# Turning and spreading the token weights of the first expert mixture in a two-block MetaFormer kernel

## The chip, the cores and the metric

The kernel runs on the 8 cores of one Trainium2 chip. Each core works on one image of the batch, from its own inputs, and the cores don't exchange anything. The metric is the device time of one execution in microseconds (us), taken on the slowest core.

## The reference, cut to what matters

An image is 128 channels by 256 pixels. Two blocks follow each other, each a token mixer and a mixture of experts with a residual connection: deformable attention and mixture 1, then a channel attention and mixture 2. A mixture sees each pixel as a token of 128 channels and has 8 experts with 512 hidden units. Mixture 1 is this:

```
logits = x_flat @ gate_w.T                       # 256 tokens, 8 experts
vals, idx = top_k(logits, 2)
w = softmax(vals)                                # two weights per token
comb = zeros(256, 8); comb[token, idx] += w      # the token weights
for e in range(8):
    h = gelu(x_flat @ w1[e].T + b1[e])
    y = h @ w2[e].T + b2[e]
    out += comb[:, e:e+1] * y                    # token weight e scales the expert's output
```

Every expert is computed for every token; the token weights, mostly zeros, do the choosing.

## The kernel before, in words

On chip the activations lie with channels on the 128 partitions and the 256 pixels along the free dimension. A product in full precision is made of three products in the rounded 32-bit type: each operand is split into a rounded part and the rest, and rounded by rounded, rounded by rest and rest by rounded are summed in PSUM. For weights the rounded part (`wh`) is made by ScalarE (L600) or by a casting DMA (L1002), the rest (`wl`) by GpSimd (L997) or VectorE (L738). For hidden values ScalarE or VectorE rounds (`hh`, L685 and L932) and VectorE takes the rest (`hl`, L934). `wl` of mixture 2's last expert is written near the end of the program only.

A mixture's 32 hidden tiles (8 experts, 4 tiles of 128 hidden units) are worked in 17 units: 15 of two tiles, two of one. For a unit TensorE makes the first layer (L453 to L455, `hidden`), ScalarE the Gelu in place in PSUM (L676), then comes the rounding, VectorE takes the rest (`split`), and TensorE makes the second layer (L512, L513, L516, `output`), where the third product waits for the rest. TensorE runs the first layers four units ahead (`LEAD`). After an expert's second layer VectorE multiplies its output with the token weight (`weigh`, L948), and GpSimd adds that to the sum (L1022). The last terms are added on VectorE (L965) and TensorE (L422, L425), which turn the result to tokens for the next block.

The order of work on each engine is written out by hand: every engine has one queue, and semaphores tie the queues together. Constants such as `SPREAD_AT` and `CB_AT` say after which unit a step stands in TensorE's and in ScalarE's queue.

The token weights of mixture 1 are made on VectorE between the rests of units 0 and 1 (`share_two`): `comb` is [128 tokens, 2 halves, 8 experts] (L902), and its semaphore `comb_done` releases GpSimd's weight rests and TensorE's spreads. For weighing, row e of the weights has to stand on all 128 channels. `token_weights(i)` on TensorE does this for two experts: four transposes in plain 32-bit, each of a column of `comb` broadcast to 128 by 128 (L546), into one of the banks pA and pB. ScalarE copies that bank to `cb` (L670; the first such copy is behind unit 3's Gelu and a weight piece), and weighing reads it. There are four spreads in mixture 1, two after unit 1's second layer, one after unit 4's and one after unit 6's. In mixture 2 only one spread is made so; the other rows go through DRAM.

Of the kernel before, what the change touches and what calls it, by code (L numbers as in the profile page):

```python
# [14 lines left out]
F32 = mybir.dt.float32  # L15
F32R = mybir.dt.float32r
BF16 = mybir.dt.bfloat16
U32 = mybir.dt.uint32
ALU = mybir.AluOpType
# [3 lines left out]
P = 128  # L23
CORES, SIDE = 8, 16
PIX = SIDE * SIDE
TT = PIX // P
# [4 lines left out]
E, HID = 8, 512  # L31
J = HID // P
# [48 lines left out]

SPREAD_AT = ([1, 1, 4, 6], [1])
CB_AT = ([3, 5, 7, 9], [3])
TURNED_AT = 1
ROW_PARTS = ((2, 5), (5, E))
WEIGH_AFTER = 3
# [18 lines left out]
def metaformer(nc, x, xt, params, weights_in, out):  # L105
    ctx = ExitStack()
    with ctx:
        def sb(name, shape, dt=F32):
            return ctx.enter_context(nc.sbuf_tensor(name, shape, dt))
# [4 lines left out]
        def sem(name):  # L114
            return ctx.enter_context(nc.semaphore(name))

        def flat(a):
            return a.rearrange("p a b -> p (a b)")
# [3 lines left out]
        def col(name):  # L122
            return par[:, COL[name][0]:COL[name][1]]
# [9 lines left out]
        wl = [sb(f"wl{l}", [P, E, 2 * J, P], F32R) for l in range(2)]  # L133
# [15 lines left out]
        xn = sb("xn", [P, TT, P])  # L149
# [44 lines left out]
        up = sb("up", [P, TT, E])  # L194
# [5 lines left out]
        both = sb("both", [P, TT, E])  # L200
        den = sb("den", [P, TT])
        rden = sb("rden", [P, TT])
        comb = sb("comb", [P, TT, E])


        hh = sb("hh", [P, H_RING, 2 * PIX], F32R)
# [46 lines left out]
        gate_mm, shift_done, ex_done, down_done, comb_done = (sem("gate_mm"), sem("shift_done"), sem("ex_done"),  # L253
                                                              sem("down_done"), sem("comb_done"))
        cb_mm, cb_sb = sem("cb_mm"), sem("cb_sb")
        comb_t_mm, comb_t_sb, rows_out = sem("comb_t_mm"), sem("comb_t_sb"), sem("rows_out")
        rows_in = [sem(f"rows_in{i}") for i in range(len(ROW_PARTS))]
        h_mm, gelu_done, hi_act, hi_dve, lo_done = (sem("h_mm"), sem("gelu_done"), sem("hi_act"), sem("hi_dve"),
                                                    sem("lo_done"))
# [3 lines left out]
        group, ident = col("group"), col("ident")  # L263
# [5 lines left out]
        def tile(a, t):  # L269
            return a[:, t * P:(t + 1) * P]  # L270
# [30 lines left out]
        def unit_bank(u):  # L301

            return (pH[u % H_BANKS] if len(UNIT[u]) == 2 else (pA, pB)[u - UNITS + 2])[:, 0:len(UNIT[u]) * PIX]
# [32 lines left out]
        def _(pe):  # L336
            mm, transpose = nc.tensor.matmul, nc.tensor.transpose
# [114 lines left out]
            def three(bank, hi, lo, mh, ml, first, last):  # L452
                mm(bank, hi, mh, start=first, stop=False)  # L453
                mm(bank, lo, mh, start=False, stop=False)  # L454
                return mm(bank, hi, ml, start=False, stop=last)  # L455

            def experts(n):


                bank, other = ((pA, pB), (pB, pA))[n]  # L460
# [3 lines left out]
                def piece_ready(i):  # L464
                    pe.wait_ge(*split_off(i))

                def hidden(u, piece=None):

                    e = UNIT[u][0] // J
                    if UNIT[u][0] % J == 0:  # L470
                        piece_ready(2 * (n * E + e))

                    if u == 3:
                        pe.wait_ge(resid_done, n + 1)
                    if u == UNITS - 2:
                        pe.wait_ge(cb_sb, E // 2 + n)
                        if n == 1:
                            pe.wait_ge(comb_t_sb, 1)  # L480
                    parts = [(unit_bank(u)[:, i * PIX:(i + 1) * PIX], wh[n][:, e, t % J, :], wl[n][:, e, t % J, :])
                             for i, t in enumerate(UNIT[u])]
                    if u == 0:

                        for i, (part, hi, lo) in enumerate(parts):
                            mm(part, hi, xh[:], start=i == 0, stop=False, skip_group_check=True)
                            mm(part, lo, xh[:], start=False, stop=False, skip_group_check=True)
                        pe.wait_ge(x_lo, n + 1)
                        for part, hi, lo in parts:
                            last = mm(part, hi, xl[:], start=False, stop=True, skip_group_check=True)  # L490
                    else:
                        for i, (part, hi, lo) in enumerate(parts):
                            if i == 1 and piece is not None:
                                piece_ready(piece)
                            last = three(part, hi, lo, xh[:], xl[:], True, True)
                    last.then_inc(h_mm, 1)
# [40 lines left out]
                def token_weights(i):  # L537


                    pe.wait_ge(comb_done, n + 1)  # L540
                    if i >= 2:
                        pe.wait_ge(cb_sb, n * E // 2 + i - 1)
                    to = (bank, other)[i % 2]
                    for e in range(2 * i, 2 * i + 2):
                        for t in range(TT):
                            last = transpose(tile(to, e % 2 * TT + t), comb[:, t, e:e + 1].to_broadcast([P, P]), ident)  # L546
                    last.then_inc(cb_mm, 1)

                def turned_weights():

# [10 lines left out]
                for k in range(UNITS):  # L561
                    output(k)
                    if k + LEAD < UNITS - 2:
                        hidden(k + LEAD, second_piece(k + 1))
                    if k == TAIL_AT:
                        hidden(UNITS - 2)
                        hidden(UNITS - 1)
                    if n == 1 and k == TURNED_AT:
                        turned_weights()
                    for i, at in enumerate(SPREAD_AT[n]):  # L570
                        if at == k:
                            token_weights(i)
# [8 lines left out]
        def _(act):  # L581
# [76 lines left out]
            def experts(n):  # L658
# [28 lines left out]
                for k in range(UNITS):  # L687
# [12 lines left out]
                    if n == 0 and k < len(HI_PIECES["gelu"]):  # L700
                        weights_hi(HI_PIECES["gelu"][k])
                    if n == 1 and k == CB_AT[n][0]:
                        act.wait_ge(comb_t_mm, 1)
                        fn(comb_t[:], other[0:E, 0:PIX], ACT.Copy).then_inc(comb_t_sb, 1)
                    for i, at in enumerate(CB_AT[n]):
                        if at == k:
# [14 lines left out]
        def _(dve):  # L721
            tt, ts, stt, red = (nc.vector.tensor_tensor, nc.vector.tensor_scalar, nc.vector.scalar_tensor_tensor,
                                nc.vector.tensor_reduce)
# [3 lines left out]
            def link(ins):  # L727

                steps[0] += 1
                ins.then_inc(dve_step, 1)  # L730
                dve.wait_ge(dve_step, steps[0])
# [28 lines left out]
            def attention():  # L760
                nc.vector.memset(bns[:, :, :, 6:9], 0.0).then_inc(eps_clear, 1)
                dve.wait_ge(eps_clear, 1)
                for m, eps in enumerate(LN_EPS):
                    last = nc.vector.memset(bns[:, m, :, 8:9], eps * P)
# [7 lines left out]
                for a in range(2):  # L772
                    last = ts(off_mask[:, a], group, col("w_off2")[:, a:a + 1], None, ALU.mult)
# [16 lines left out]
                for t in range(TT):  # L790
                    last = stt(dist[:, 1 + t].rearrange("p (g s) -> p g s", s=POS),
                               th[:, 1].rearrange("p (g s) -> p g s", s=POS), OFFSET_SCALE * PIX_SCALE,
                               spread(col("far_x")[:, t * POS:(t + 1) * POS], 1, HEADS), ALU.mult, ALU.add)
# [39 lines left out]
                normalise(1, x1t)  # L833
                dve.wait_ge(par_in, 16)
                gates = par[:, COL["gate0"][0]:COL["gate1"][1]].rearrange("p (l e) -> p l e", l=2)
                link(nc.vector.tensor_copy(gate_parts[:, :, 0], gates))
                tt(gate_parts[:, :, 1], gates, gate_parts[:, :, 0].bitcast(F32), ALU.subtract).then_inc(dve_const, 1)
                weights_lo(LO_PIECES["norm1"])
# [20 lines left out]
            def experts(n):  # L859
                bank, other = ((pA, pB), (pB, pA))[n]  # L860
# [33 lines left out]
                def share_two():  # L894

                    link(mark())
                    tt(both[:], is1[:], is2[:], ALU.add)
                    link(tt(is1[:], is1[:], is2[:], ALU.subtract))
                    dve.wait_ge(ex_done, 1)
                    ts(both[:], both[:], 0.5, None, ALU.mult)  # L900
                    link(tt(up[:], is1[:], ex[:, :, 0:1].to_broadcast([P, TT, E]), ALU.mult))
                    stt(comb[:], up[:], 0.5, both[:], ALU.mult, ALU.add).then_inc(comb_done, 1)  # L902

                def share_all():

# [46 lines left out]
                for k in range(UNITS):  # L952
                    split(k)
                    if k == 0:
                        (share_two, share_all)[n]()
                    if k == 1 and n == 1:
                        share_all_ends()
                    if WEIGH_AFTER <= k < UNITS - 2 and (k - WEIGH_AFTER) % 2 == 0:
                        weigh((k - WEIGH_AFTER) // 2)
# [148 lines left out]
```

## Time and profile before

| | us |
|---|---|
| median of 3 runs | 85.75 (85.75 to 85.81) |
| the profiled execution | 85.67 |
| its span, slowest core | 83.9 (all cores: 83.4 to 83.9) |
| TensorE busy | 76.5 |
| VectorE busy | 60.8 |
| ScalarE busy | 59.8 |
| GpSimd busy | 52.9 |

The times and the trace are of one core, the slowest; a busy time is the sum over its instructions, and times in a timeline count from the span's first instruction. The profiled execution's own time is 1.8 us longer than its span. The granted clock of TensorE is 1.00 in every stretch shown, which is the 2.4 GHz level. Mixture 1 lies between about 21 and 46 us, mixture 2 between 56 and 81.

### The profile page before, as it was taken

How to read it: one execution, taken by the hardware profiler on the slowest of the kernel's cores; microseconds unless marked ns; L12 is line 12 of the kernel's file. 1: busy time of each engine (PE TensorE's matmuls, PEld its weight loads, DVE VectorE, ACT ScalarE, POOL GpSimd, SP SyncE). 2: the span in 40 equal slices, each digit the busy share in tenths (PEclk: the TensorE clock that was granted, in tenths of full speed). 3: DMA queues.
4: the chain of work that ended last, by engine and by line, in shares of the span. 5: the costliest groups of instructions: out<-in, count | busy, mean ns of one | idle time of the engine just before them, and what ended most of it. 6: DMA issues, size and time to landing. Idle time of an engine off the chain costs nothing.

```text
span 83.9 us, 1678 instructions; the slowest of 8 cores (83.4 to 83.9 us)
## 1 busy us (share of the span) xinstructions
PE 76.5 (91%) x541; PEld 63.4 (76%) x541; DVE 60.8 (72%) x177; ACT 59.8 (71%) x140; POOL 52.9 (63%) x61
## 2 busy tenths in 40 slices
PE   5997988899999999999999987989999999999940
PEld 2355457254999999999998744639999999999930
DVE  1244658877996846669998767547898995999980
ACT  4243998596999999999999035536969987696700
POOL 1030020579949899999967098892049999996300
PEclk9999999999999999999999999999999999999999
DMA  1479999999999999999999972610000382000001
GB/s 20 117 164 300 322 238 334 268 336 252 334 309 299 295 303 332 324 328 340 346 309 311 299 274 98 213 45 0 0 0 8 86 198 99 0 0 0 0 0 63
DMA packets 4920, 15.86 MB, mean 189 GB/s; under 512 B 552, under 2 KB 1200, under 8 KB 4912
## 3 DMA queue, kind: packets, MB, share of 16 engines
q1 hardware_dynamic: 3040, 9.58, 37.9%
q0 software_dynamic: 1584, 5.77, 23.2%
q10 hardware_dynamic: 288, 0.41, 2.1%
q8 instruction: 4, 0.07, 0.3%
q14 instruction: 4, 0.03, 0.1%
HBM read 15.62 MB, written 0.14 MB: 188 GB/s over the span
## 4 chain that ended last, share of the span: by engine, by line
PE 38%; POOL 24%; issue 18%; DVE 12%; DMA 3%; ACT 1%; POOLq 0%; DVEq 0%; ACTq 0%
POOL wl L997 13%; POOL wh L1002 6%; PE pY L516 5%; PE pY L512 5%; PE pY L513 4%; PE pH L453 4%; PE pH L455 4%; PE pH L454 4%; POOL rstd L1007 3%; DMA xt_in<-in_xt 3%; PE pH L342 2%; POOL acc L1022 2%; DVE bns L745 1%; PE pA L368 1%; PE pY L358 1%
## 5 line engine op out<-in xcount | busy, mean ns | idle before, releaser
L997 POOL TENSOR_TENSOR wl<-raw,wh 128x512 fp32r<-128x512 f32 x27 | 34.1, 1283 | 7.1 <-DVE comb L922 4.8
L676 ACT ACTIVATE pH<-pH,par 128x256 f32<-128x256 f32 x60 | 24.1, 452 | 3.4 <-PE pH L455 2.2
L934 DVE TENSOR_TENSOR hl<-pH,hh 128x512 fp32r<-128x512 f32 x30 | 20.4, 688 | 4.9 <-ACT hh L685 4.4
L512 PE MATMUL pY<-hh,wh 128*128 128x256 f32 x64 | 18.3, 286 | 0.0
L516 PE MATMUL pY<-hl,wh 128*128 128x256 f32 x64 | 18.2, 285 | 0.0
L513 PE MATMUL pY<-hh,wl 128*128 128x256 f32 x64 | 17.9, 280 | 0.0
L342 PE MATMUL pH<-idle 128*128 128x512 bf16 x57 | 16.5, 421 | 0.9 <-DVE idle L977 0.9
L453 PE MATMUL pH<-xh,wh 128*128 128x256 f32 x56 | 15.9, 284 | 0.0
L455 PE MATMUL pH<-xl,wh 128*128 128x256 f32 x56 | 15.8, 282 | 0.0
L454 PE MATMUL pH<-xh,wl 128*128 128x256 f32 x56 | 15.8, 282 | 0.0
L685 ACT ACTIVATE hh<-pH 128x512 fp32r<-128x512 f32 x19 | 11.4, 600 | 1.6
L516 PEld LDWEIGHTS pY<-hl,wh 128*128 128x128 f32 x64 | 12.1, 188 | 0.2
L513 PEld LDWEIGHTS pY<-hh,wl 128*128 128x128 f32 x64 | 12.1, 189 | 0.0
L512 PEld LDWEIGHTS pY<-hh,wh 128*128 128x128 f32 x64 | 12.1, 189 | 0.0
L342 PEld LDWEIGHTS pH<-idle 128*128 128x128 bf16 x57 | 6.3, 113 | 6.2 <-issue 1.9
L453 PEld LDWEIGHTS pH<-xh,wh 128*128 128x128 f32 x56 | 10.6, 189 | 0.0
L454 PEld LDWEIGHTS pH<-xh,wl 128*128 128x128 f32 x56 | 10.6, 189 | 0.0
L455 PEld LDWEIGHTS pH<-xl,wh 128*128 128x128 f32 x56 | 10.6, 189 | 0.0
L1022 POOL TENSOR_TENSOR acc<-acc,prod 128x256 f32<-128x256 f32 x10 | 7.3, 735 | 2.3 <-DVE prod L948 2.0
L1002 POOL DMA_DIRECT2D wh<-in_weights x11 | 6.1, 584 | 3.5 <-DVE att L822 3.5
L932 DVE CAST hh<-pH 128x512 fp32r<-128x512 f32 x11 | 7.5, 683 | 0.8 <-ACT pH L676 0.7
L948 DVE SCALAR_TENSOR_TENSOR prod<-pY,par,cb 128x256 f32<-128x256 f32 x15 | 7.2, 477 | 1.1 <-PE pY L516 1.0
(225 smaller groups left out, 112.2 us busy)
## 6 DMA issues: line engine op xcount, KB each, us to landing
raw<-in_weights SPq DMA_DIRECT2D x16, 512.0 KB, 9.4
wh<-in_weights POOLq DMA_DIRECT2D x11, 512.0 KB, 15.3
cb<-comb_rows SPq DMA_DIRECT2D x2, 384.0 KB, 5.5
par<-in_params ACTq DMA_DIRECT2D x1, 249.5 KB, 5.7
par<-in_params ACTq DMA_DIRECT2D x1, 152.0 KB, 3.0
xt_in<-in_xt SPq DMA_DIRECT2D x1, 128.0 KB, 2.8
x_c<-in_x SPq DMA_DIRECT2D x1, 128.0 KB, 5.6
out<-x_moe SPq DMA_DIRECT2D x1, 128.0 KB, 1.9
```

The source lines that it names most:

```text
L342: mm(pH[1][:], idle[:].to_broadcast([P, P]), idle[:].to_broadcast([P, 4 * P]), start=True, stop=True)
L453: mm(bank, hi, mh, start=first, stop=False)
L454: mm(bank, lo, mh, start=False, stop=False)
L455: return mm(bank, hi, ml, start=False, stop=last)
L512: mm(y, hi, ring(hh, K)[:, part], start=j == 0, stop=False)
L513: mm(y, lo, ring(hh, K)[:, part], start=False, stop=False)
L516: last = mm(y, hi, ring(hl, K)[:, part], start=False, stop=j == J - 1)
L676: last = fn(one, one, ACT.Gelu, bias=col(f"b1_{n}")[:, t:t + 1])
L685: fn(ring(hh, K), unit_bank(u), ACT.Copy).then_inc(hi_act, 1)
L934: tt(ring(hl, K), unit, ring(hh, K).bitcast(F32), ALU.subtract).then_inc(lo_done, 1)
L997: tt(w_rows(wl, i), raw_rows(i), w_rows(wh, i).bitcast(F32), ALU.subtract).then_inc(w_lo["pool"], 1)
L1002: nc.gpsimd.dma_start(flat(wh[e // E][:, e % E]), weights_in[e // E, e % E])\
```

## The change

For mixture 1 the 16 transposes of broadcast columns are replaced. VectorE makes the token weights twice, rounded (`comb_hi`) and in full, and writes the rounded part and the rest as 16 columns for each half of the tokens into the tile `xn`, whose other columns hold old values. TensorE turns the two 128 by 128 tiles of `xn` once (`turned_parts`, after unit 0's second layer) into the bank `other`. VectorE copies the 128 by 256 result to `comb_rows` in the rounded type, behind the rest of unit 2; `comb_rows` lies in the still unwritten end of mixture 2's `wl`. A spread is then one product per expert: the stationary operand is a column of `pick`, broadcast to 128 by 128, with ones in rows e and 8 + e, the moving operand is `comb_rows`. The product so adds rounded part and rest of expert e for all 256 tokens. `pick` is made once, before mixture 1. The order of the spreads and their copies by ScalarE are as before; mixture 2 is as before.

```
+PARTS_AT = 0
+ROWS_COPY_AT = 2
...
+        comb_hi = sb("comb_hi", [P, TT, E], F32R)
+        comb_rows = flat(wl[1][:, E - 1, 2 * J - TT:2 * J])
+        pick = sb("pick", [P, E], F32R)
...
                 def token_weights(i):
-                    pe.wait_ge(comb_done, n + 1)
+                    if n == 0:
+                        pe.wait_ge(comb_rows_sb, 1)
+                    else:
+                        pe.wait_ge(comb_done, 2)
                     if i >= 2:
                         pe.wait_ge(cb_sb, n * E // 2 + i - 1)
                     to = (bank, other)[i % 2]
+                    if n == 0:
+                        for e in range(2 * i, 2 * i + 2):
+                            last = mm(to[:, e % 2 * PIX:(e % 2 + 1) * PIX], pick[:, e:e + 1].to_broadcast([P, P]),
+                                      comb_rows[:], start=True, stop=True)
+                        last.then_inc(cb_mm, 1)
+                        return
                     for e in range(2 * i, 2 * i + 2):
                         for t in range(TT):
                             last = transpose(tile(to, e % 2 * TT + t), comb[:, t, e:e + 1].to_broadcast([P, P]), ident)
                     last.then_inc(cb_mm, 1)
+                def turned_parts():
+                    pe.wait_ge(comb_done, 1)
+                    for t in range(TT):
+                        last = transpose(tile(other, t), xn[:, t], ident)
+                    last.then_inc(comb_rows_mm, 1)
...
+                    if n == 0 and k == PARTS_AT:
+                        turned_parts()
...
+                tt(pick[:], ident[:, 0:E], ident[:, E:2 * E], ALU.add)
                 link(nc.vector.tensor_copy(gate_parts[:, :, 0], gates))
...
                     link(tt(up[:], is1[:], ex[:, :, 0:1].to_broadcast([P, TT, E]), ALU.mult))
-                    stt(comb[:], up[:], 0.5, both[:], ALU.mult, ALU.add).then_inc(comb_done, 1)
+                    stt(comb_hi[:], up[:], 0.5, both[:], ALU.mult, ALU.add)
+                    link(stt(comb[:], up[:], 0.5, both[:], ALU.mult, ALU.add))
+                    nc.vector.tensor_copy(xn[:, :, 0:E], comb_hi[:].bitcast(F32))
+                    tt(xn[:, :, E:2 * E], comb[:], comb_hi[:].bitcast(F32), ALU.subtract).then_inc(comb_done, 1)
...
                     split(k)
                     if k == 0:
                         (share_two, share_all)[n]()
+                    if n == 0 and k == ROWS_COPY_AT:
+                        dve.wait_ge(comb_rows_mm, 1)
+                        nc.vector.tensor_copy(comb_rows[:], other[:, 0:PIX]).then_inc(comb_rows_sb, 1)
```

## Rows read from the trace of the kernel before

**Rows 1.** The page's chain that ended last, shares of the span by engine.

```profile
PE 38%; POOL 24%; issue 18%; DVE 12%; DMA 3%; ACT 1%; POOLq 0%; DVEq 0%; ACTq 0%
```

**Rows 2.** Busy time by stretch: stretch, length, then busy us (instructions) of each engine.

```profile
core 7: us, PE busy (x) PEld busy (x) DVE busy (x) ACT busy (x) POOL busy (x), PEclk, DMA share, GB/s
26.00:46.00 20.00, 20.00 (x170) 19.88 (x170) 15.10 (x27) 19.17 (x45) 18.68 (x18) 1.00 1.06 319
```

**Rows 3.** ScalarE's timeline in mixture 1: start, length, instruction, idle time before.

```profile
26.56 0.81 ACT L676 ACTIVATE pH<-pH,par 128x256 f32<-128x256 f32 x2
27.27 0.64 ACT L600 ACTIVATE wh<-raw 128x512 fp32r<-128x512 f32 x1
27.80 0.61 ACT L670 ACTIVATE cb<-pA 128x512 f32<-128x512 f32 x1
...
39.59 0.81 ACT L676 ACTIVATE pH<-pH,par 128x256 f32<-128x256 f32 x2
40.47 0.81 ACT L676 ACTIVATE pH<-pH,par 128x256 f32<-128x256 f32 x2
```

**Rows 4.** TensorE's timeline around the first two spreads.

```profile
25.59 0.28 PE L512 MATMUL pY<-hh,wh 128*128 128x256 f32 x1
25.71 0.28 PE L513 MATMUL pY<-hh,wl 128*128 128x256 f32 x1
25.86 0.38 PE L516 MATMUL pY<-hl,wh 128*128 128x256 f32 x1
...
27.14 0.60 PE L546 MATMUL pA<-par,comb 128*128 128x128 f32 x4
27.58 0.60 PE L546 MATMUL pB<-par,comb 128*128 128x128 f32 x4
```

**Rows 5.** VectorE's timeline around the token weights.

```profile
24.24 0.17 DVE L892 TENSOR_TENSOR is<-par,top_at 128x16 f32<-128x16 f32 x1
24.45 0.18 DVE L897 TENSOR_TENSOR both<-is 128x16 f32<-128x16 f32 x1
...
25.03 0.17 DVE L902 SCALAR_TENSOR_TENSOR comb<-up,both 128x16 f32<-128x16 f32 x1
25.12 0.69 DVE L934 TENSOR_TENSOR hl<-pH,hh 128x512 fp32r<-128x512 f32 x1
26.18 0.69 DVE L934 TENSOR_TENSOR hl<-pH,hh 128x512 fp32r<-128x512 f32 x1 [0.37 <-ACT hh L685]
...
28.12 0.69 DVE L934 TENSOR_TENSOR hl<-pH,hh 128x512 fp32r<-128x512 f32 x1
28.73 0.47 DVE L948 SCALAR_TENSOR_TENSOR prod<-pY,par,cb 128x256 f32<-128x256 f32 x1
```

**Rows 6.** VectorE's timeline in the second half of mixture 1.

```profile
36.45 0.69 DVE L934 TENSOR_TENSOR hl<-pH,hh 128x512 fp32r<-128x512 f32 x1 [0.80 <-ACT hh L685]
...
39.59 1.29 DVE L934 TENSOR_TENSOR hl<-pH,hh 128x512 fp32r<-128x512 f32 x2
...
44.50 0.42 DVE L934 TENSOR_TENSOR hl<-pA,hh 128x256 fp32r<-128x256 f32 x1 [0.32 <-ACT hh L685]
...
45.68 0.43 DVE L965 TENSOR_TENSOR acc<-acc,prod 128x256 f32<-128x256 f32 x1
```

**Rows 7.** TensorE's timeline at units 13 (first layer) and 10 (second layer).

```profile
40.15 0.28 PE L455 MATMUL pH<-xl,wh 128*128 128x256 f32 x1
...
40.50 0.28 PE L516 MATMUL pY<-hl,wh 128*128 128x256 f32 x1
```

**Rows 8.** TensorE's timeline after mixture 1.

```profile
46.25 0.46 PE L422 MATMUL pA<-par,acc 128*128 128x128 f32 x2 [0.17 <-DVE acc L965]
```

**Rows 9.** GpSimd's timeline in mixture 1.

```profile
25.29 3.78 POOL L997 TENSOR_TENSOR wl<-raw,wh 128x512 fp32r<-128x512 f32 x3 [1.19 <-DVE comb L902]
29.29 0.74 POOL L1022 TENSOR_TENSOR acc<-resid,prod 128x256 f32<-128x256 f32 x1 [0.22 <-DVE prod L948]
...
43.66 0.74 POOL L1022 TENSOR_TENSOR acc<-acc,prod 128x256 f32<-128x256 f32 x1 [0.69 <-DVE prod L948]
```

**Rows 10.** Groups by line: busy us, mean ns of one, idle us before.

```profile
L862 DVE TENSOR_TENSOR xl<-pA,xh 128x256 fp32r<-128x256 f32 x1 | 0.4, 424 | 0.1
```

More of the change, by code:

```diff
@@ L256, in metaformer @@
         comb_t_mm, comb_t_sb, rows_out = sem("comb_t_mm"), sem("comb_t_sb"), sem("rows_out")
+        comb_rows_mm, comb_rows_sb = sem("comb_rows_mm"), sem("comb_rows_done")
         rows_in = [sem(f"rows_in{i}") for i in range(len(ROW_PARTS))]
```

## The prediction, made before the change was run

> **What bounds the kernel now.** The order of reading is: the chain of waits, one table of busy time for the stretch that the change lies in, and then the timelines of ScalarE, TensorE, VectorE and GpSimd in that stretch. The chain gives TensorE 38%, GpSimd 24% and "issue" 18% [rows 1]; GpSimd's share is its own queue of weight rests, and it doesn't tell what ends mixture 1. The table does: from 26 to 46 us TensorE is busy 20.00 of 20.00 us, ScalarE 19.17, GpSimd 18.68, VectorE 15.10 [rows 2]. Two engines are full at once, so a microsecond saved on one of them need not show. Which of the two sets the end is read at the end itself. TensorE's first product after mixture 1 (L422, at 46.25) waits for VectorE's sum L965 [rows 8]; L965 stands in VectorE's queue behind the rests of the last two units, and these wait for ScalarE (0.32 us "<-ACT hh", at 44.50) [rows 6]. So the end of mixture 1 is the end of ScalarE's queue.
>
> ScalarE runs that queue without a gap: unit 3's Gelu at 26.56, a weight piece 0.71 later, the first spread (call it cb0) 0.53 after that [rows 3]. It waits for TensorE at one later place that matters: between units 12 and 13 the step is 0.88 us (39.59 to 40.47) where such a Gelu pair takes 0.71, a wait of about 0.16 [rows 3]; the releaser is unit 13's last first-layer product, at 40.15 + 0.28 = 40.43 [rows 7]. That 0.16 us is all that a faster TensorE can hand to ScalarE there. The reverse also holds: a delay put on ScalarE before 39.6 us shows at the end only by what exceeds 0.16.
>
> **The change part by part.** (1) The shares on VectorE. Before, the last step (L902) starts at 25.03 and unit 1's rest at 25.12. Small operations that don't wait for each other start 0.09 us apart (25.03 to 25.12), one that does starts 0.21 after its source (24.24 to 24.45) [rows 5]. Three are added: comb_hi at 25.03, comb at 25.12, then, after a wait on both, the copy at 25.33, the rest at 25.42, unit 1's rest at 25.51. So comb_done comes at 25.42 + 0.18 = 25.60 in place of 25.20, and unit 1's rest is 0.39 late. From below the added work is 3 x 0.09 = 0.27 us, if the wait hides; from above it is 3 x 0.21 + 0.09 = 0.72, if every one of them waited out its source. I take 0.39, the rows as they stand.
>
> The Trainium skill's page "VectorE: DVE Perf Modes", section on the TRN2 errata, says that an instruction reading SBUF pays a fixed latency exposed between instructions, (N + 151)/0.96 ns in the fitted case: 174 ns for 16 elements, an estimate by that page. The trace agrees on the duration (0.17 us for L902) and not on the spacing (0.09). By that rule the four small steps up to unit 1's rest would take 0.70 in place of 0.48; a rival below is of this kind.
>
> (2) The two transposes ahead of unit 1's second layer. TensorE would start that layer at 25.59 [rows 4]; comb_done and a handover of 0.05 (25.12 + 0.69 = 25.81 to L516 at 25.86 [rows 4, 5]) let the transposes start at about 25.7. Four transposes take 0.44 (27.14 to 27.58), so one takes 0.11 and the two 0.22; products of 256 columns follow each other in 0.12 [rows 4]. The layer's third product would then be due at about 26.16, but it needs unit 1's rest: 25.51 + 0.69 + 0.05 = 26.25. It started at 25.86 before. So the wait for VectorE hides both transposes and the wait for comb, and TensorE is 0.39 late from here on, by VectorE's 0.39 alone. If that cover went, the transposes would cost at most their own 0.22.
>
> (3) The copy of the turned rows. VectorE's next rest (26.18) had 0.37 us of idle time in front of it [rows 5] and needn't move: unit 1's now ends at 26.20, and an operation behind a rest starts 0.61 after it (28.12 to 28.73 [rows 5]), here at 26.12. The copy follows 0.61 after 26.18, that is at 26.79; the nearest row, the subtraction that reads 128x256 from PSUM, takes 0.42 [rows 10], so the rows lie ready at 27.21. TensorE comes to the first spread at 27.14 + 0.39 = 27.53: no wait, 0.27 us to spare after the handover. From above, a copy priced like a 128x512 rest (0.69) ends at 27.48 and is still just in time. The copy ends before VectorE's next work has its input.
>
> (4) The spreads. Sixteen transposes of 0.11 are 1.76 us on TensorE; eight products of 0.12 are 0.96, with the two transposes 1.18. Spreads 0 and 1 stand together: 0.48 in place of 0.88. TensorE, 0.39 late before them, is 0.01 early after them, 0.21 early after the third and 0.41 after the fourth (0.24 in place of 0.44 each).
>
> (5) What ScalarE gets. cb0 needs spread 0. It now ends at 27.53 + 0.12 + 0.28 = 27.93, plus 0.05: ScalarE can start at 27.98, and it started at 27.80 [rows 3], directly behind its own queue. So ScalarE loses 0.18 us at cb0. The three other spreads come early and change nothing, as their readers are back to back on ScalarE.
>
> (6) Down to the end. ScalarE's 0.18 goes unit by unit to VectorE, which waits for ScalarE at 36.45 and then has no gap [rows 6]. Unit 10's rest, 39.59 + 0.68 = 40.27, moves to 40.45. The product that reads it stood at 40.50 [rows 7]; TensorE, 0.41 early, would come at 40.09 and now waits until 40.50. Its lead is gone there. Unit 13's first layer lies before it, so the 0.16 wait of ScalarE does vanish: ScalarE's end moves by 0.18 - 0.16 = +0.02 us. The rest of the path (44.50, L965 at 45.68, L422 at 46.25) is a chain behind it and moves by the same.
>
> (7) Edits costed at nothing. The pick column is one small operation more (0.09) before mixture 1; the subtraction L862 behind it had 0.1 us of idle time in front of it, waiting for ScalarE [rows 10], which hides it; without that, 0.09. GpSimd's weight rests wait for comb (1.19 us, until 25.29) and start 0.40 later; 0.22 of it is taken up at 29.29, where GpSimd waited for the first product, and the rest at 43.66, with 0.69 of idle time [rows 9]. The loads that SP issues behind those rests come 0.2 to 0.4 later, and no row shows an engine waiting for one of them in this stretch. The first weighing (28.73 [rows 5]) needs cb0, now ready at 27.98 + 0.61 = 28.59: 0.14 to spare.
>
> The sum is +0.02 us on the profiled execution: 85.67 (span 83.9) becomes 85.69. The median of the runs shown lies 0.08 above that execution, so the forecast is 85.77.
>
> **The rivals.** *The delay at cb0 doesn't come* (TensorE's 0.39 is smaller, because VectorE's added steps hide in the time it waits anyway): then only the 0.16 gain is left, 85.75 - 0.16 = 85.59. For it: VectorE idles 0.37 soon after. Against it: that idle time lies behind unit 1's rest, not before it. *TensorE is the bound*, as its 20.00 of 20.00 us says: then its lead of 0.41 arrives in full, 85.34, or 85.16 with all of 1.76 - 1.18 = 0.58. Against it: L422 waits for L965, and at 40.50 TensorE is 0.23 us ahead of being held by VectorE. *The shares cost their full latency* (the other side): the added steps take 0.72, unit 1's rest and with it TensorE and cb0 come another 0.33 late, ScalarE loses 0.51 and gets 0.16 back: 85.75 + 0.35 = 86.10. It decides for slower once the added steps pass 0.55 us. Against it: every unlinked pair in the trace starts 0.08 to 0.10 apart; for it: two of the new operations write strided columns of a wide tile, which no row shows. *The product isn't the one the columns say* (two passes, as for plain 32-bit operands): eight of them would cost 1.92, more than the 1.76 removed; but both operands are of the rounded type, and such products take 0.12 in the rows.
>
> **How the numbers follow.** A measurement of this kernel tells about 0.2%, 0.17 us, from no change. Chances: the forecast 0.56 (its own range, from 0.1 us either way in the time of cb0: 85.66 to 85.90), no delay at cb0 0.16, TensorE as the bound 0.07, full latency 0.18, the two-pass product 0.03. Slower takes the last two but for 0.05 and 0.06 of the forecast: 0.22. Faster takes TensorE as the bound, 0.07 of the second case and 0.04 of the forecast: 0.18. The rest is 0.60. The range reaches from the second case to the full latency, 85.55 to 86.10, and leaves out TensorE as the bound and what lies beyond either end.
>
> **What would show it right or wrong.** In the changed profile: comb_done some 0.4 us after the old place against the logits; L516 of unit 1 waiting for VectorE behind the two transposes; the eight products 0.12 apart with no wait in front of the first; cb0 some 0.18 late; no 0.16 us wait between ScalarE's units 12 and 13; TensorE waiting for unit 10's rest; L422 still released by L965, at the old time within 0.1. The forecast is wrong if cb0 isn't late, if the copy is what the first product waits for, or if ScalarE has gaps between 28 and 39 us.

## The result and the profile after

The changed kernel takes 86.16 us (median of 9 runs, 86.03 to 86.53), the kernel before beside it 85.75 (9 runs, 85.34 to 85.94): a ratio of 1.0066, with a 95% interval of 1.005 to 1.0081, so 0.43 to 0.69 us slower. It was forecast at 85.77. The profiled execution took 86.21 us with a span of 84.4 on core 5, the slowest; the other cores lie between 83.7 and 84.1.

The chain of waits and the table of busy time answer to [rows 1, 2]:

```profile
PE 33%; POOL 24%; issue 16%; DMA 14%; DVE 6%; ACT 2%; SPq 1%; POOLq 0%; DVEq 0%
```

```profile
26.00:46.00 20.00, 19.98 (x164) 19.50 (x163) 15.56 (x30) 19.15 (x45) 19.04 (x18) 1.00 1.05 326
```

The table looks as before. In a full stretch busy time says little here: what changed is when things start. VectorE's timeline ahead of mixture 1, the changed kernel (start, length, instruction, idle time before):

```profile
19.57 0.41 DVE L782 TENSOR_SCALAR xn<-pB,mv,rstd 128x128 f32<-128x128 f32 x1 [0.45 <-POOL rstd L1038]
19.89 0.16 DVE L860 TENSOR_TENSOR pick<-par 128x8 fp32r<-128x8 f32 x1
19.97 0.17 DVE L861 CAST gate_parts<-par 128x16 fp32r<-128x16 f32 x1
20.17 0.18 DVE L862 TENSOR_TENSOR gate_parts<-par,gate_parts 128x16 fp32r<-128x16 f32 x1
20.65 0.69 DVE L762 TENSOR_TENSOR wl<-raw,wh 128x512 fp32r<-128x512 f32 x1 [0.31 <-issue]
21.26 0.42 DVE L887 TENSOR_TENSOR xl<-pA,xh 128x256 fp32r<-128x256 f32 x1
```

The weight rest L762 stands idle 0.31 us for nothing that the profile names, and `xl` behind it, with which mixture 1 begins, is late. The kernel before, the same place on its core 7:

```profile
19.35 0.41 DVE L758 TENSOR_SCALAR xn<-pB,mv,rstd 128x128 f32<-128x128 f32 x1 [0.45 <-POOL rstd L1007]
19.87 0.18 DVE L837 TENSOR_TENSOR gate_parts<-par,gate_parts 128x16 fp32r<-128x16 f32 x1
19.97 0.68 DVE L738 TENSOR_TENSOR wl<-raw,wh 128x512 fp32r<-128x512 f32 x1
```

Core 5 also begins the norm at 19.57 where core 7 of the kernel before began at 19.35, which is the core's own scatter. So times of mixture 1 in the changed profile stand 0.22 + 0.31 = 0.53 us later than in [rows 3 to 9] before anything else is compared. VectorE around the token weights (answers to [rows 5]), TensorE (to [rows 4, 7, 8]) and ScalarE (to [rows 3]):

```profile
25.57 0.17 DVE L927 SCALAR_TENSOR_TENSOR comb_hi<-up,both 128x16 fp32r<-128x16 f32 x1
25.66 0.17 DVE L928 SCALAR_TENSOR_TENSOR comb<-up,both 128x16 f32<-128x16 f32 x1
25.87 0.17 DVE L929 COPY xn<-comb_hi 128x16 f32<-128x16 f32 x1
25.95 0.17 DVE L930 TENSOR_TENSOR xn<-comb,comb_hi 128x16 f32<-128x16 f32 x1
26.04 1.37 DVE L962 TENSOR_TENSOR hl<-pH,hh 128x512 fp32r<-128x512 f32 x2
27.32 0.41 DVE L986 CAST wl<-pB 128x256 fp32r<-128x256 f32 x1
```

```profile
26.17 0.44 PE L568 MATMUL pB<-par,xn 128*128 128x128 f32 x2
...
26.77 0.39 PE L522 MATMUL pY<-hl,wh 128*128 128x256 f32 x1
...
28.07 0.39 PE L555 MATMUL pA<-wl,pick 128*128 128x256 f32 x2
28.30 0.39 PE L555 MATMUL pB<-wl,pick 128*128 128x256 f32 x2
...
40.72 0.28 PE L519 MATMUL pY<-hh,wl 128*128 128x256 f32 x1
41.01 0.39 PE L522 MATMUL pY<-hl,wh 128*128 128x256 f32 x1
41.24 0.28 PE L518 MATMUL pY<-hh,wh 128*128 128x256 f32 x1
...
42.18 0.28 PE L461 MATMUL pH<-xl,wh 128*128 128x256 f32 x1
...
46.86 0.46 PE L428 MATMUL pA<-par,acc 128*128 128x128 f32 x2
```

```profile
27.81 0.64 ACT L624 ACTIVATE wh<-raw 128x512 fp32r<-128x512 f32 x1
28.50 0.60 ACT L694 ACTIVATE cb<-pA 128x512 f32<-128x512 f32 x1
...
40.26 1.53 ACT L700 ACTIVATE pH<-pH,par 128x256 f32<-128x256 f32 x4
41.88 0.60 ACT L709 ACTIVATE hh<-pH 128x512 fp32r<-128x512 f32 x1
42.51 0.81 ACT L700 ACTIVATE pH<-pH,par 128x256 f32<-128x256 f32 x2
43.41 0.60 ACT L709 ACTIVATE hh<-pH 128x512 fp32r<-128x512 f32 x1
43.90 0.45 ACT L700 ACTIVATE pA<-pA,par 128x256 f32<-128x256 f32 x1
```

One core's timeline holds its own scatter, so the stages were read from the timelines of all cores. A: from the norm's last step on VectorE (L758 before, L782 after) to ScalarE's first Gelu of mixture 1. B: from there to the first spread copy cb0. C: from cb0 to the rounding of the last two single tiles on ScalarE (the first of the two). D: from there to the first rest (`xl`) of mixture 2. E: from that to the last product weighed on VectorE. Medians over the cores, in us, with the experiments told below, each value good to about 0.01; e9, e10, e13 and e14 ran once each, so they have no ratio:

| kernel | A | B | C | D | E | ratio to before |
|---|---|---|---|---|---|---|
| before | 2.39 | 6.04 | 16.21 | 12.15 | 24.29 | |
| after | 2.71 | 6.23 | 16.12 | 12.15 | 24.48 | 1.0066 |
| e1_pick_only | 2.71 | 6.06 | 16.12 | 12.15 | 23.98 | 1.0008 |
| e2_pick_behind_rest | 2.39 | 6.21 | 16.12 | 12.15 | 24.48 | 1.0042 |
| e3_early_dummy | 2.63 | 6.05 | 16.12 | 12.15 | 23.98 | 1.0003 |
| e4_fewer_transposes | 2.39 | 6.04 | 16.13 | 12.15 | 24.26 | 0.9997 |
| e5_pad_96 | 2.40 | 6.04 | 16.35 | 12.14 | 24.49 | |
| e6_pad_32 | 2.40 | 6.05 | 16.13 | 12.15 | 24.11 | |
| e7_new_tiles_last | 2.71 | 6.22 | 16.14 | 12.15 | 24.29 | |
| e8_pick_late_pad_32 | 2.39 | 6.21 | 16.12 | 12.15 | 23.98 | |
| e9_pad_64 | 2.40 | 6.04 | 16.23 | 12.15 | 24.33 | |
| e10_pad_32_behind_rings | 2.39 | 6.05 | 16.22 | 12.15 | 24.30 | |
| e11_one_fill_less | 2.39 | 6.21 | 16.14 | 12.15 | 24.49 | 1.004 |
| e12_pad_32_again | 2.39 | 6.04 | 16.13 | 12.15 | 23.99 | 0.9963 |
| e13_pad_32_between_rings | 2.39 | 6.05 | 16.23 | 12.15 | 24.26 | |
| e14_pad_128 | 2.39 | 6.05 | 16.25 | 12.15 | 24.32 | |

For e5 to e8 only the cores with a granted clock of 1.00 stand in the table (cores 0 to 3, 2 and 3, 2 and 3, 0 and 1): on the chip that ran them the others had about 0.96, and their ratios (e6 0.9944, 0.9926 to 0.9963; e7 0.9977, 0.9961 to 0.9992; e8 0.9904, 0.9869 to 0.9939; none for e5) are no prices at full clock.

The loss is 0.32 in A, 0.19 in B and 0.19 in E, less 0.09 in C: 0.61 us, inside the measured 0.43 to 0.69. Of the four, B was forecast with its size and C with 0.16; A and E were not forecast at all. In the experiments the stages add up to the ratio within 0.2 us only: in e1 and e3 their sums are 0.06 and 0.15 us under the kernel before, and the ratios show no change.

### The profile page after: what moved, and what is told of

The parts are those of the page before. It is cut to its first block, busy times and chain, and to the rows that moved or that the text cites. A ratio compares the mean times of both kernels' runs of the same rounds, so it can differ in the third digit from the quotient of the medians.

```text
span 84.4 us, 1671 instructions; the slowest of 8 cores (83.7 to 84.4 us)
## 1 busy us (share of the span) xinstructions
PE 75.9 (90%) x535; PEld 62.8 (74%) x535; DVE 62.0 (73%) x182; ACT 59.5 (70%) x140; POOL 52.9 (63%) x61
## 4 chain that ended last, share of the span: by engine, by line
PE 33%; POOL 24%; issue 16%; DMA 14%; DVE 6%; ACT 2%; SPq 1%; POOLq 0%; DVEq 0%
POOL wl L1028 13%; DMA raw<-in_weights 11%; POOL wh L1033 5%; PE pY L522 5%; PE pY L518 5%; PE pY L519 5%; PE pH L459 4%; PE pH L460 4%; PE pH L461 4%; DMA xt_in<-in_xt 3%; POOL acc L1053 3%; POOL rstd L1038 3%; ACT wh L624 1%; PE pH L348 1%; PE pH L438 1%
## 5 line engine op out<-in xcount | busy, mean ns | idle before, releaser
L348 PE MATMUL pH<-idle 128*128 128x512 bf16 x57 | 15.8, 408 | 0.9 <-DVE idle L1008 0.9
L1038 POOL TENSOR_TENSOR rstd<-mv,half 128x2 f32<-128x2 f32 x4 | 2.9, 716 | 7.3 <-DVE mv L771 7.3
```

The costliest lines, as they stand in the source:

```text
L348: mm(pH[1][:], idle[:].to_broadcast([P, P]), idle[:].to_broadcast([P, 4 * P]), start=True, stop=True)
```

## The experiments

### The wait ahead of mixture 1

**The pick column alone** (before, with the column formed and used by nothing):

```
+        pick = sb("pick", [P, E], F32R)
...
+                tt(pick[:], ident[:, 0:E], ident[:, E:2 * E], ALU.add)
                 link(nc.vector.tensor_copy(gate_parts[:, :, 0], gates))
```

> The kernel before with one edit: the pick column is computed, in the place where the change computes it, and read by nobody. In the changed kernel the weight rest behind it (0.69 us) started 0.31 us late, with a wait that no row explains, on every core, and unit 0's Gelu came 0.3 us late with it. Theory A (the one small operation in this place causes that wait): the same 0.31 us wait in front of the weight rest, unit 0's Gelu 0.3 us late, and the whole 0.25 to 0.35 us slower (ratio 1.003 to 1.004). Theory B (the wait belongs to something else of the change, and the pick column is hidden as the prediction said): no wait, ratio 1.000 within 0.001.

Measured: 1.0008 (0.9998 to 1.0018), no change; and yet stage A is 2.71, all that the changed kernel loses there. The total hides it, because E fell to 23.98 and C to 16.12. The time alone would have acquitted the column.

**The pick column later** (after, with the same line behind the weight rest of norm 1):

```
-                tt(pick[:], ident[:, 0:E], ident[:, E:2 * E], ALU.add)
                 link(nc.vector.tensor_copy(gate_parts[:, :, 0], gates))
...
                 weights_lo(LO_PIECES["norm1"])
+                tt(pick[:], ident[:, 0:E], ident[:, E:2 * E], ALU.add)
```

> The changed kernel with one edit: the pick column is computed behind the weight rest of the normalisation instead of ahead of the gate columns. Theory A (place or number of VectorE's instructions ahead of the rest): the 0.31 us wait is gone, unit 0's Gelu is back, and of the 0.57 us by which the change is slower about 0.3 go: ratio 1.002 to 1.004, what is left being the late first spread. Theory B (the wait belongs to the rest of the change): the wait stays and the ratio is 1.0055 to 1.0075.

Measured: 1.0042 (1.0029 to 1.0055). A is 2.39 again; B, C and E stay as in the changed kernel. So the place of the column costs 0.32 us by the stages, about 0.2 by the ratios, and some 0.3 us of the loss lies elsewhere.

**Another instruction, far ahead** (before, with one small fill among VectorE's first instructions, into a new tile of 4 bytes a partition behind `comb`):

```
+        spare = sb("spare", [P, 1])
...
             nc.vector.memset(ones[:], 1.0)
+            nc.vector.memset(spare[:], 1.0)
```

> The kernel before with one edit: VectorE fills one more column of ones (a tile that nobody reads) among its first instructions, before any data has arrived, some 19 us ahead of the weight rest. Theory A1 (what counts is how many instructions stand in VectorE's queue ahead of the rest, a bubble at a fixed place in the instruction stream): the same 0.31 us wait in front of the same weight rest, ratio 1.003 to 1.004, as with the pick column in place. Theory A2 (the pick operation itself holds what stands close behind it): no wait there, ratio 1.000 within 0.001.

Measured: 1.0003 (0.999 to 1.0017), where a ratio of 1.003 to 1.004 was expected with the wait: A is 0.24 late, and E fell to 23.98 as in e1 (the new tile moves the tiles behind it; more on that below). The timeline (core 5) shows the same wait at the same weight rest, though the added instruction stands 19 us ahead of it and has nothing to do with it:

```profile
19.68 0.18 DVE L838 TENSOR_TENSOR gate_parts<-par,gate_parts 128x16 fp32r<-128x16 f32 x1
20.16 0.69 DVE L739 TENSOR_TENSOR wl<-raw,wh 128x512 fp32r<-128x512 f32 x1 [0.31 <-issue]
```

**One instruction less, far ahead** (after, with the pick column where the change put it):

```
-                for m, eps in enumerate(LN_EPS):
-                    last = nc.vector.memset(bns[:, m, :, 8:9], eps * P)
+                nc.vector.memset(bns[:, 0::2, :, 8:9], LN_EPS[0] * P)
+                for m in (1, 3):
+                    last = nc.vector.memset(bns[:, m, :, 8:9], LN_EPS[m] * P)
```

> The changed kernel with two of VectorE's four fills at the start done by one instruction, so one instruction less on VectorE long before the pick column, which stays where it is. Theory C (the wait of 0.31 us stands at a fixed count of VectorE's instructions): it is gone, from the norm to the rest 1.36 us as before in place of 1.70, while mixture 2 stays at 24.48; the ratio to the kernel before is 1.003 to 1.004. Theory D (the pick column itself, by what it reads or writes, holds the rest up): the wait and 1.70 us stay, the ratio 1.0066.

Measured: 1.004 (1.0008 to 1.0072), A back at 2.39 (core 5):

```profile
19.84 0.15 DVE L861 TENSOR_TENSOR pick<-par 128x8 fp32r<-128x8 f32 x1
19.92 0.17 DVE L862 CAST gate_parts<-par 128x16 fp32r<-128x16 f32 x1
20.12 0.17 DVE L863 TENSOR_TENSOR gate_parts<-par,gate_parts 128x16 fp32r<-128x16 f32 x1
20.21 0.68 DVE L762 TENSOR_TENSOR wl<-raw,wh 128x512 fp32r<-128x512 f32 x1
```

The column is there and the wait is gone. Theory D, that the column itself holds the rest up, falls; the wait stands at a fixed count of VectorE's instructions. By that count it falls one instruction later in the kernel before, behind the 0.68 us weight rest, where it leaves no line; one instruction more ahead brings it behind the 0.18 us `gate_parts`, which is too short to hide it. e3 splits the price: its A is 0.24 late without the column, so the wait shows with 0.24, and the column's own step adds 0.08 once its cover is used up. The Trainium skill's page "Runtime: NRT & Kernel Launch", section "Instruction fetch mechanics", says that an engine fetches its instructions in blocks of 256 while earlier ones run, and that crossing a block is "mostly hidden". A wait tied to a count would suit such a crossing, but no run here shows one: on the cores of the changed kernel the first recorded packet of an instruction queue starts 22.8 to 24.8 us into the span, over 2 us behind the wait. What VectorE waits for stays open.

### What ends mixture 1

**A shorter TensorE** (before, with one transpose in place of four in the third and the fourth spread; part of the token weights of experts 4 to 7 is left out):

```
+                    few = n == 0 and i >= 2
-                    for e in range(2 * i, 2 * i + 2):
-                        for t in range(TT):
+                    for e in range(2 * i, 2 * i + (1 if few else 2)):
+                        for t in range(1 if few else TT):
```

> The kernel before with the third and fourth spread made of one transpose instead of four each (the token weights of experts 4 to 7 are then mostly not the right ones; everything else runs as before). TensorE has 6 x 0.11 = 0.66 us less to do before unit 8. Theory S (ScalarE's queue ends mixture 1; TensorE can give back only the 0.16 us wait between ScalarE's units 12 and 13 and some hundredths at unit 14): 0.15 to 0.22 us faster, ratio 0.9975 to 0.9985, and TensorE waits for VectorE's rests of units 8 to 10. Rival P (TensorE is the bound of mixture 1, busy 20.00 of 20.00 us): 0.5 to 0.66 us faster, ratio 0.992 to 0.994.

Measured: 0.9997 (0.9988 to 1.0007). Six transposes of 0.11, 0.66 us, are gone from TensorE, and C is 0.08 shorter. The rival "TensorE is the bound" falls; the 0.15 to 0.22 us expected by theory S were missed too, for the 0.16 of the forecast could not be had in full. TensorE and ScalarE of this kernel (core 5), around unit 14:

```profile
39.80 0.28 PE L513 MATMUL pY<-hh,wl 128*128 128x256 f32 x1
40.10 0.39 PE L516 MATMUL pY<-hl,wh 128*128 128x256 f32 x1
```

```profile
40.97 0.60 ACT L686 ACTIVATE hh<-pH 128x512 fp32r<-128x512 f32 x1
41.59 0.81 ACT L677 ACTIVATE pH<-pH,par 128x256 f32<-128x256 f32 x2
42.49 0.60 ACT L686 ACTIVATE hh<-pH 128x512 fp32r<-128x512 f32 x1
```

The kernel before, core 7, at the same step:

```profile
41.56 0.28 PE L455 MATMUL pH<-xl,wh 128*128 128x256 f32 x1
```

```profile
41.37 0.60 ACT L685 ACTIVATE hh<-pH 128x512 fp32r<-128x512 f32 x1
41.89 0.81 ACT L676 ACTIVATE pH<-pH,par 128x256 f32<-128x256 f32 x2
```

In e4 TensorE waits at 39.80 to 40.10 (0.30 in place of 0.12) for VectorE's rest of unit 10, and unit 14's first layer stands behind that in its queue. So ScalarE, freed of its wait between units 12 and 13, waits for unit 14 instead: 0.62 us from rounding to Gelu, where the kernel before has 0.52. The changed kernel does the same: 41.88 to 42.51 is 0.63, and the next such step, 43.41 to 43.90, is 0.49.

The wait itself has a price. A second-layer product that was held lasts 0.38 to 0.39 us in place of 0.28, and the next one follows it in 0.22 in place of 0.12 (41.01 to 41.24 in the changed kernel). On the eight cores of the changed kernel 16 third products of the two mixtures came over 0.18 us behind the one ahead of them, and 16 on those of e4; each was followed only after 0.22 to 0.23. So a hold costs TensorE 0.10 us more than the wait.

### Why mixture 2 takes longer

Nothing of the change lies in mixture 2, and its stage E is 0.19 longer in after and in e2, 0.31 shorter in e1 and e3, and unchanged in e4. TensorE is all but without a gap there, and what differs is the pitch of its products. The last second-layer products of mixture 2, the changed kernel (core 5), the kernel before (core 7), and e12 (core 0); from the first to the last line shown are twelve steps each:

```profile
79.48 0.28 PE L522 MATMUL pY<-hl,wh 128*128 128x256 f32 x1
...
80.92 0.28 PE L522 MATMUL pY<-hl,wh 128*128 128x256 f32 x1
```

```profile
78.86 0.28 PE L516 MATMUL pY<-hl,wh 128*128 128x256 f32 x1
...
80.27 0.28 PE L516 MATMUL pY<-hl,wh 128*128 128x256 f32 x1
```

```profile
78.04 0.28 PE L517 MATMUL pY<-hl,wh 128*128 128x256 f32 x1
...
79.40 0.28 PE L517 MATMUL pY<-hl,wh 128*128 128x256 f32 x1
```

That is 1.44, 1.41 and 1.36 us, or 120, 118 and 113 ns a product, with the same columns and the same granted clock of 1.00. What the kernels differ in is where tiles lie: the change adds 64 and 32 bytes a partition (`comb_hi`, `pick`) ahead of the two rings of hidden parts (`hh`, `hl`), e1 adds 32, e4 nothing; e3 adds 4, and its E is that of e1 (whether the allocation makes 32 of them is not on record). Pads that no instruction touches put this to the test.

**96 bytes, as in the change** (before, one line added):

```
         comb = sb("comb", [P, TT, E])
+        pad = sb("pad", [P, 24])
```

> The kernel before with 96 bytes a partition left empty right behind the tile of the token weights, no instruction added: the rings of hidden parts, the spread weights and the products then stand where the changed kernel has them. Theory A (the place of these tiles sets the pitch of TensorE's products): the pitch goes from 118.5 to 120.0 ns, mixture 2 lasts 24.48 us instead of 24.29, the ratio is 1.002 to 1.003. Theory B (the number of instructions ahead, or the code's layout, sets it): the pitch stays 118.5 ns, mixture 2 24.29, the ratio 1.000.

Measured: 87.28 us beside 87.14 on that chip; E is 24.48 to 24.50, as in the changed kernel, on all eight cores, whose granted clock in mixture 2 was 1.00. C also rises, to 16.35: ScalarE's step between units 12 and 13 is 1.02 us on core 1 (39.66 to 40.68, with 0.22 us put down to TensorE's first layer) in place of 0.88.

**32 bytes, as in e1**, `pad = sb("pad", [P, 8])` in the same place:

> The same with 32 bytes left empty, the shift that e1_pick_only had. Theory A: the pitch falls to about 116.5 ns, mixture 2 lasts 23.98 us (0.31 less), no wait of 0.31 ahead of the weights' rest, so the ratio is about 0.996. Theory B: pitch, mixture 2 and time as before, the ratio 1.000.

Measured: 86.68 beside 87.14; E is 23.98 to 23.99 on core 3 and on cores 4 to 7, and 24.26 to 24.38 on the three others (granted clock in mixture 2 0.99 to 1.00). Core 2 has a late weighing of the kind told under "Versions that gain"; what holds cores 0 and 1 up stays open.

**The changed kernel with its two tiles allocated last**, behind `prod`, the instructions untouched:

> The changed kernel with its two new tiles laid behind all others, so that the rings and the spread weights keep the places they had before; the instructions are the same. Theory A: mixture 2 lasts 24.29 us again in place of 24.48; the wait of 0.31 ahead of the weights' rest and the 0.19 of the first spread copy stay, 0.35 + 0.19 - 0.09 = 0.45 us over the kernel before, the ratio 1.005 (1.0066 as it was). Theory B: nothing changes, mixture 2 24.48, the ratio 1.0066.

Measured: E is 24.29 on the two cores, and 24.25 to 24.31 on the others, as in the kernel before, while A (2.71) and B (6.22) stay as in the changed kernel. So 0.19 us of the loss is the place of the tiles alone; the expected ratio of 1.005 can't be judged on that chip. Theory B falls with e5 and e7 together.

**64 bytes:**

> The kernel before with 64 bytes a partition left empty behind the token weights. So far mixture 2 (from its first rest to its last product weighed) took 24.29 us with no shift, 23.99 with 32 bytes and 24.48 with 96. Theory A1 (the place of the tiles behind matters and nothing else): any value of its own for 64 bytes, the same on all undisturbed cores, and every stage ahead of mixture 1 as before. Theory B1 (only a shift that is no multiple of 64 bytes changes the pitch): 24.29 us as with no shift.

Measured: E 24.33 (24.32 to 24.34 over all cores), where six cores of the kernel before have 24.24 to 24.31 and two, with a late weighing (told under "Versions that gain"), 24.44 and 24.46. That is too near to tell the two theories apart.

**32 bytes behind the rings**, ahead of `comb_t`, `cb` and `prod`:

> The kernel before with 32 bytes left empty behind the two rings of hidden parts, so that only the turned weights, the spread weights and the products move. Theory A2 (the rings' place sets the pitch, since TensorE reads them): mixture 2 stays at 24.29 us, pitch 118.5 ns. Theory A3 (the place of the spread weights and products, which VectorE, GpSimd and ScalarE use beside TensorE, sets it): 23.99 us, pitch 116.5 ns.

Measured: E 24.30. Moving the spread weights and products alone does nothing; the rings have to move.

**32 bytes between the rings**, so that only the rests `hl` move:

> The kernel before with 32 bytes left empty between the ring of rounded hidden parts and the ring of their rests, so the rounded parts stay and the rests move. If the rests' place alone sets the pitch: mixture 2 23.99 us. If the place of the rounded parts alone does: 24.29 us. If the two places relative to each other do, or both: a value that is neither.

Measured: E 24.26 (24.25 to 24.26 over all cores), next to 24.29. The rests' ring alone doesn't do it, so the place of the rounded parts `hh` is needed for the effect; no run moves `hh` alone.

**128 bytes ahead of both rings:**

> The kernel before with 128 bytes left empty behind the token weights, so both rings move by 128. If the pitch depends on the place within 128 bytes: mixture 2 24.29 us as with no shift. If it depends on the place in a longer stretch: another value.

Measured: E 24.32. With shifts of 0, 32, 64, 96 and 128 bytes E is 24.29, 23.99, 24.33, 24.48 and 24.32; whether it repeats after 128 bytes is not shown, for 24.32 lies as near to the 24.33 of 64 bytes as to 24.29. The timelines of all cores narrow it down to some extent. In mixture 2 the median step behind a second-layer product is 117 to 119 ns in the kernel before, 114 to 116 in e12 and 120 in the changed kernel, by the kind of product; behind a first-layer product, which reads neither ring, it is 119 to 120, 117 to 121 and 120. So more of the difference stands at the products that read the rings. Why the place changes the pitch stays open: TensorE reads `hh` while ScalarE and VectorE write it, and no run here separates these.

### Versions that gain

**The changed kernel with the column behind the rest, its tiles last, and 32 bytes of pad:**

> The changed kernel with the pick column formed behind the weights' rest, its two new tiles laid last and 32 bytes left empty behind the token weights. Theory A: no wait of 0.31, the first spread copy 0.19 late, 0.09 given back, mixture 2 0.31 shorter: 0.21 us under the kernel before, the ratio 0.9975. Theory B: mixture 2 stays at 24.48 and the ratio is that of e2_pick_behind_rest, 1.004.

Measured: 86.22 beside 87.14. By the stages, on the cores at full clock, A is 2.39 and E 23.98; B's 0.17 remains. From the norm to the last product it takes 60.84 us, the kernel before 61.09.

**The kernel before with 32 bytes of pad, again:**

> The kernel of e6_pad_32 once more, the kernel before with 32 bytes left empty: mixture 2 23.99 us in place of 24.29, nothing else, so the ratio is 0.996 to 0.997 where the clock is whole. By the rival (the place doesn't matter) 1.000.

Measured: 85.29 us beside 85.51, ratio 0.9963 (0.994 to 0.9987), as expected: faster than both kernels by less than 1%. Some cores don't get the whole of it: two of the eight have E at 24.22 and 24.43. On core 4 TensorE loses time once to a rest that is late:

```profile
69.93 0.48 DVE L949 SCALAR_TENSOR_TENSOR prod<-pY,par,cb 128x256 f32<-128x256 f32 x1 [1.22 <-PE pY L517]
```

```profile
71.36 0.28 PE L514 MATMUL pY<-hh,wl 128*128 128x256 f32 x1
71.79 0.40 PE L517 MATMUL pY<-hl,wh 128*128 128x256 f32 x1 [0.15 <-DVE hl L935]
```

On core 0, whose E is 24.07, that wait for the first product with the other rows is 0.83 us, and no such gap follows. The line puts the wait down to TensorE's L517, but that product had ended at 69.30 on core 4. The trace settles it: the first of the two DMAs that bring the other rows from DRAM into `cb` was issued at 64.71 and landed at 69.85, and the weighing starts 0.08 us after that. On every core of every run here on which this weighing waited for more than 0.05 us, it started 0.08 us after that landing. Where it waited more than 1.0 us (cores 6 and 7 of the kernel before, one core each of e1, e6 and e10, two of e12), E is 0.15 to 0.44 us longer than the medians of 24.29 without a shift of the rings and 23.99 with 32 bytes.

## Why the prediction was wrong, by its own steps

Steps (1) to (5) held. With the 0.53 us of offset added, (1) put `comb_hi` at 25.56 and unit 1's rest at 26.04; they came at 25.57 and 26.04, so four small steps took 0.47. By the formula on the Trainium skill's page "VectorE: DVE Perf Modes", section on the TRN2 errata, they would take 0.70, an estimate; the trace doesn't bear that out. (2) put the third product of unit 1 at 26.78 behind the two transposes: 26.77. (3) put the copy at 27.32, and that is its start; the first product waited for nothing. (4) put the spreads at 28.06, ended by 28.54: they begin at 28.07, and the next layer at 28.52. (5) said cb0 0.18 late: B is 0.19 longer. The rivals "no delay at cb0" and "full latency" fall with (1) and (5), "TensorE is the bound" with e4 (85.75 - 0.58 is 85.17, not its 85.16), and the two-pass product with the spreads' 0.23 for two. That "full latency" gave 86.10, close to the 86.16 measured, is luck: its delay did not occur, and most of the loss lies in A and E.

Step (6) was mis-sized. The 0.16 wait did vanish, and TensorE was held at unit 10's rest at 41.01 (40.50 + 0.53 = 41.03 was the working). But the step took TensorE to go on from there as it did before, and left out what the hold itself costs: the next product follows in 0.22 in place of 0.12. So unit 14's first layer is 0.09 late (42.18 against 41.56 + 0.53), and about 0.1 of ScalarE's gain comes back as a wait one unit later. C gives 0.09 in place of 0.16; the few hundredths that are left come in ahead of unit 12's Gelu (27.80 to 39.59 is 11.79, 28.50 to 40.26 is 11.76). e4, e6 and e12 make TensorE's part shorter in other ways and get the same 0.08. This alone would have made the sum +0.10 in place of +0.02, still no measurable change.

Step (7) is the one that failed, twice over. "The pick column" was priced as an instruction with idle time to cover it, and that part was right: in e11 the column stands in its place and A is as before (though the line of `xl` in [rows 10] names no engine that its idle time waits for). The step did not price that one instruction more on VectorE shifts the whole queue behind it against a wait at a fixed count, 0.32 us in A. And the new tiles, with mixture 2 behind them, have no term in it: none of mixture 2's instructions changed, but its data had moved by 96 bytes, 0.19 us in E. Neither was among the rivals, and the row of the weight rest (19.97 in the kernel before, directly behind `gate_parts`) gives no hint of the first: the wait is hidden there and leaves no line.

## What to carry to other kernels

When a kernel that is full on two engines gets a new instruction or a new tile, look in the profile at stages the change doesn't touch, and price them by an experiment that changes only the count (one dummy) or only the place (one empty pad). A new tile belongs behind the hot ones, or the pad ahead of them should be chosen by a measured sweep; here 32 empty bytes gained 0.1 to 0.5 us, about as much as the change lost. And a total of "no change" can be two effects that cancel: e1 would have cleared the guilty column if only its time had been read.

## What the runs showed of the hardware

A wait of 0.31 us, marked "issue", stood at a fixed count of VectorE's instructions and on all eight cores of the changed kernel; one instruction more or less, 19 us earlier, exposed or hid it. What it waits for was not shown.

The pitch of products of the rounded 32-bit type with 256 columns was 113 to 120 ns in the last twelve steps of mixture 2, at the same granted clock of 1.00, depending on where the rings of hidden parts lay. With the rings moved by 0 to 128 bytes, in steps of 32, the medians of E went from 23.99 to 24.48 us; the place of the rounded parts is needed for it.

A product on TensorE that was held for its input cost 0.10 us beyond the wait: the next product followed in 0.22 us in place of 0.12.
